# A decoder layer with a mixture of experts: routing a tile ahead, moments taken in the stage before, down weights loaded early, loop bodies of twelve

### What is the reference?

```python
x = x + attn(_layernorm(x), ...)
x = x + xattn(_layernorm(x), ctx, ...)
x = x + ffn(_layernorm(x), gate_w, W1, W2, W3, Ws1, Ws2, Ws3)

def _gate(xt, gate_w):                       # 4 groups of 4 experts
    scores = sigmoid(xt @ gate_w.T)
    group_scores = scores.reshape(T, 4, 4).max(-1)
    gmask = one_hot(top_k(group_scores, 2)[1], 4).sum(1)
    masked = (sg * gmask[:, :, None]).reshape(T, 16)
    idx = top_k(masked, 4)[1]
    w = take_along_axis(scores, idx, -1)
    return w / w.sum(-1, keepdims=True), idx

def ffn(x):
    g = silu(h1) * h3 * combine[:, :, None]  # each token in its 4 experts, INNER = 176
    y = einsum('tei,edi->td', g, W2)
    z = (silu(xt @ Ws1.T) * (xt @ Ws3.T)) @ Ws2.T    # shared experts, inner 352
    return y + z
```

### What was edited?

- Moments: `bn_stats` and `bn_aggr` of x2 are taken by VectorE in cross attention, once for each 128 rows, kept in a tile `moments`, and no longer taken for each tile in `route_stage`, which works out all 32 scales in one go (`scales`).
- Routing: tile 0 is routed fully ahead of the loop. In the loop the logits, the choice, the weights and the places of tile s+1 stand among the shared chunks of tile s. The logits are taken with the gate weights as the stationary side (16 x 512) and turned back by `turn_e`. There are three row and slot buffers in place of two.
- x2 is copied into the first sum a tile at a time from SyncE's queue, in place of one transfer from ScalarE's.
- Down weights: `raw_down` lies over buffers of the routing that are free by then, is loaded in 4 transfers near the end of `route_stage`, and is split at the beginning of `pair_stage`, the low part by VectorE alone in place of VectorE and GpSimd. TensorE waits for it ahead of the first down product.
- Bodies of 12 tiles in place of 8. The number of sums becomes a constant, 2.

```diff
-UNITS = 8
+UNITS = 12
+SUMS = 2
+ROWS = 3
@@ route_stage, sync
+            def start_sums(t):
+                part = slice(t * TILE, (t + 1) * TILE)
+                sp.dma_start(sums[0][part, :], x2[part, :]).then_inc(S["x_copied"], 16)
...
             for t in range(NT):
                 if t + 2 < NT:
                     load_x(t + 2)
+                start_sums(t)
...
+            sp.wait_ge(S["h_ready"], SHARED_CHUNKS * (NT - 1))
+            sp.wait_ge(S["xn_ready"], NT)
+            sp.wait_ge(S["route_step"], NT * ROUTE_STEPS)
+            for t in (NT - 3, NT - 2):
+                sp.wait_ge(S[f"sent{t % ROWS}"], (t // ROWS + 1) * JT * TOP * 16)
+            for n in range(4):
+                part = slice(n * 4 * DOWN_COLS, (n + 1) * 4 * DOWN_COLS)
+                sp.dma_start(raw_down[:, part], down_src[:, part]).then_inc(S["down_raw_in"], 16)
@@ route_stage, tensor
             turn(0)
             logits(0)
+            turn_e(0)
+            places(0)
             for s in range(NT):
                 hidden(u)
-                places(s)
+                if r < NT:
+                    turn(r)
                 if s > 0:
-                    down(u - 2)
                     down(u - 1)
                 hidden(u + 1)
+                if r < NT:
+                    logits(r)
+                down(u)
+                if r < NT:
+                    turn_e(r)
                 hidden(u + 2)
-                if s + 1 < NT:
-                    turn(s + 1)
-                down(u)
-                if s + 1 < NT:
-                    logits(s + 1)
+                down(u + 1)
+                if r < NT:
+                    places(r)
@@ route_stage, scalar
-            act.dma_start(sums[0][0:TOKENS, :], x2).then_inc(S["x_copied"], 16)
@@ route_stage, vector
-            moments(0)
+            scales()
             turn(0)
+            rank_groups(0)
             choose(0)
+            weigh(0)
+            find_places(0)
             for s in range(NT):
                 gated(u)
-                find_places(s)
+                if r < NT:
+                    turn(r)
                 if s > 0:
                     g_low(u - 1)
-                if s + 1 < NT:
-                    moments(s + 1)
+                g_low(u)
+                if s > 0:
+                    for n in range(1 + 2 * s, 3 + 2 * s):
+                        split(n)
                 gated(u + 1)
-                g_low(u)
+                if r < NT:
+                    rank_groups(r)
+                g_low(u + 1)
+                if r < NT:
+                    choose(r)
                 gated(u + 2)
-                g_low(u + 1)
-                if s + 1 < NT:
-                    turn(s + 1)
-                    choose(s + 1)
-                for n in range(SHARED_CHUNKS + 2 * s, SHARED_CHUNKS + 2 * s + 2):
-                    split(n)
+                if r < NT:
+                    weigh(r)
+                    find_places(r)
@@ pair_stage, sync
-            for e in range(EXPERTS):
-                if e >= 4:
-                    done = "down_lo_done_pool" if e - 4 in BY_POOL else "down_lo_done"
-                    sp.wait_ge(S[done], lows_before(e - 4) + 1)
-                sp.dma_start(stage[e % 4], down_src[:, e * DOWN_COLS:(e + 1) * DOWN_COLS]).then_inc(down_in[e % 4], 16)
             first = values(tile_row[0:1, 0:UNITS])
-            sp.wait_ge(S["down_lo_done"], EXPERTS - len(BY_POOL))
-            sp.wait_ge(S["down_lo_done_pool"], len(BY_POOL))
@@ cross_stage, vector
+            def statistics(wait, base, u):
...
+                dve.bn_stats(x2_stats[j][:], res[j][:]).then_inc(S["stats_ready"], 1)
+            def aggregate(wait, base, u):
...
+                dve.bn_aggr(x2_mean_var[j][:], x2_stats[j][:]).then_inc(S["aggr_ready"], 1)
...
+                dve.tensor_copy(dst.rearrange("p o m -> p (o m)"), x2_mean_var[j][:]).then_inc(S["moments_ready"], 1)
             steps(dve, [(maxima, SCORES, 0), (maxima, SCORES, 1), (shifted, MAX), (turn_o, NORMALISE), (values, VALUES), (maxima, SCORES, 2), (maxima, SCORES, 3),
-                        (project, PROJECT), (project_ct, CT)])
+                        (project, PROJECT), (project_ct, CT), (statistics, CT), (aggregate, CT)])
```

More of the change, by code:

```diff
@@ L71, in rsqrt_steps @@
         step(dve.scalar_tensor_tensor(y, scratch, 1.5, y, ALU.add, ALU.mult))
+KEPT = {}
 def constant_tiles(nc, ctx, names, args):
     tiles = {n: ctx.enter_context(nc.sbuf_tensor(n + "_sb", list(args[n].shape), args[n].dtype)) for n in names}
-    return tiles, [(tiles[n][:], args[n]) for n in names]
+    loads = [(tiles[n][:], args[n]) for n in names]
+    if names is EXPERT_CONSTANTS:
+        KEPT["moments"] = ctx.enter_context(nc.sbuf_tensor("moments", [P, TOKENS // P, 2], F32))
+    tiles["moments"] = KEPT["moments"]
+    return tiles, loads
 EXPERT_CONSTANTS = ["gate_w", "route_f32", "route_bf16"]
-ROUTE_F32 = {"token_id": JT, "spare_row": 1, "expert_no": EXPERTS, "region_row": EXPERTS, "group_before": GROUPS * GROUPS, "expert_upto": EXPERTS * EXPERTS, "tile_no": 2, "packed": 2 * 2 * (BODIES + 1)}
+ROUTE_F32 = {"token_id": JT, "spare_row": 1, "expert_no": EXPERTS, "region_row": EXPERTS, "group_before": GROUPS * GROUPS, "expert_upto": EXPERTS * EXPERTS, "tile_no": 2, "packed": 2 * WORDS * (BODIES + 1)}
 def route_const(const, name):
@@ L92, in expert_stage @@
 def expert_stage(nc, const, ident, consts_in, consts, x2, w_experts, out):
+    moments = const["moments"]
     rows = nc.dram_tensor("pair_rows", (PAD_REGION + P, ROW), F32).ap()
-    sums = [nc.dram_tensor(f"sum{i}", (TOKENS + P, D), F32).ap() for i in range(2)]
+    sums = [nc.dram_tensor(f"sum{i}", (TOKENS + P, D), F32).ap() for i in range(SUMS)]
     with ExitStack() as ctx:
@@ L106, in expert_stage, with route_stage @@
             up_lo = weights.enter_context(nc.sbuf_tensor("up_lo", [P, EXPERTS * UP_COLS], F32R))
-            route_stage(nc, const, ident, consts_in, consts, x2, w_experts, up_hi, up_lo, counts, tile_expert, tile_row, tile_words, rows, sums)
-            pair_stage(nc, const, ident, w_experts, up_hi, up_lo, tile_expert, tile_row, tile_words, rows, sums)
+            with ExitStack() as place:
+                gap = place.enter_context(nc.sbuf_tensor("gap", [P, DOWN_COLS], F32))
+                raw_down = place.enter_context(nc.sbuf_tensor("raw_down", [HALF, EXPERTS * DOWN_COLS], F32))
+            route_stage(nc, const, ident, consts_in, consts, moments, x2, w_experts, up_hi, up_lo, raw_down, counts, tile_expert, tile_row, tile_words, rows, sums)
+            pair_stage(nc, const, ident, raw_down, up_hi, up_lo, tile_expert, tile_row, tile_words, rows, sums)
         combine_stage(nc, sums, out)
-def route_stage(nc, const, ident, consts_in, consts, x2, w_experts, up_hi, up_lo, counts, tile_expert, tile_row, tile_words, rows, sums):
+def route_stage(nc, const, ident, consts_in, consts, moments, x2, w_experts, up_hi, up_lo, raw_down, counts, tile_expert, tile_row, tile_words, rows, sums):
     with ExitStack() as ctx:
@@ L119, in sem @@
             return ctx.enter_context(nc.semaphore(name))
+        pad = sb("pad_row", [P, ROW])
+        gate_hi = sb("gate_hi", [P, KD * EXPERTS], F32R)
+        gate_lo = sb("gate_lo", [P, KD * EXPERTS], F32R)
+        BLOCKS = NT * JT
+        var = sb("var3", [P, BLOCKS])
+        rstd = sb("rstd3", [P, BLOCKS])
+        scratch = sb("scratch3", [P, BLOCKS])
+        shift = sb("shift3", [P, BLOCKS])
+        tiles_i = sb("tiles_i", [P, EXPERTS], I32)
+        tiles = sb("tiles", [P, EXPERTS])
+        ends = sb("ends", [P, EXPERTS])
+        x_in = [sb(f"x_in3_{i}", [P, JT, D]) for i in range(2)]
+        xt_hi = [sb("xt_hi3_0", [P, KD, TILE], F32R)]
+        xt_lo = [sb("xt_lo3_0", [P, KD, TILE], F32R)]
+        row = {i: sb(f"row{i}", [P, JT, ROW]) for i in ((NT - 2) % ROWS, (NT - 3) % ROWS)}
+        e_exp = sb("e_exp", [EXPERTS, TILE])
+        chosen = sb("chosen", [P, JT * TOP * EXPERTS])
+        placed = sb("placed", [P, JT * TOP * EXPERTS])
+        picked = sb("picked", [P, JT * TOP * EXPERTS])
+        greater = sb("greater", [P, JT * GROUPS * GROUPS])
+        equal = sb("equal", [P, JT * GROUPS * GROUPS])
+        e_neg = sb("e_neg", [P, JT * EXPERTS])
+        score = sb("score", [P, JT * EXPERTS])
+        masked = sb("masked", [P, JT * EXPERTS])
+        place = sb("place", [P, JT * EXPERTS])
+        group_max = sb("group_max", [P, JT * GROUPS])
+        rank = sb("rank", [P, JT * GROUPS])
+        top = sb("top", [P, JT, 8])
+        top_at = sb("top_at", [P, JT, 8], U32)
+        load = sb("load", [P, JT * EXPERTS], BF16)
+        tile_load = sb("tile_load", [P, EXPERTS])
+        weight = sb("weight", [P, JT * TOP])
+        weight_sum = sb("weight_sum", [P, JT])
+        slot_f = sb("slot_f", [P, JT * TOP])
+        spacer = sb("spacer", [P, P])
+        reach = sb("reach", [P, EXPERTS * EXPERTS])
+        z = sb("z", [P, JT, D])
```

(138 more changed lines are left out.)

112 lines of the change are left out of this document (58 added, 54 removed).

### Where does the old version spend its time?

How to read it: one execution, slowest core, us unless ns; L and a number is a source line. 1 busy time by engine, 2 the same in 40 slices (tenths; PEclk the granted TensorE clock), 3 DMA queues, 4 the chain that set the end, 5 groups by cost and what they waited for, 6 DMA issues and landing times. The chain is left out here.

```text
span 2045.2 us, 51133 instructions
## 1 busy us (share of the span) xinstructions
PE 1644.0 (80%) x15230; PEld 1308.0 (64%) x15294; DVE 1460.6 (71%) x5379; ACT 1118.0 (55%) x3148; POOL 1123.0 (55%) x1701
## 2 busy tenths in 40 slices
PE   6688888888789858888888888837787649999990
PEld 4576766767667745555555555526666549998990
DVE  2679898888988847777777777717656447777772
ACT  2576766666667626666666767622232245555550
POOL 0556656566566525666666666624454436666661
PEclk9899999999999968999999999957777769999995
DMA  6100001101000010000000000042333447777767
GB/s 171 41 12 12 32 12 44 32 12 33 30 25 22 22 50 17 29 31 31 31 27 25 31 31 31 26 162 91 121 131 121 150 113 115 117 114 117 115 107 264
DMA packets 104847, 137.74 MB, mean 67 GB/s; under 512 B 12432, under 2 KB 91152, under 8 KB 104432
## 3 DMA queue, kind: packets, MB, share of 16 engines
q1 hardware_dynamic: 74496, 85.16, 13.9%
q0 software_dynamic: 28416, 40.46, 10.8%
q10 hardware_dynamic: 1808, 10.49, 1.3%
HBM read 76.28 MB, written 63.98 MB: 69 GB/s over the span
## 5 line engine op out<-in xcount | busy, mean ns | idle before, releaser
L1951 POOL TENSOR_SCALAR_AFFINE_SELECT probs<-probs 128x254 f32<-128x254 f32 (+1 forms) x1024 | 326.2, 355 | 235.8 <-ACT probs L1909 233.5
L2017 DVE CUSTOM_DVE_ANT_0 banded<-s_q,band_sb 128x192 f32<-128x192 f32 x1024 | 304.7, 353 | 127.4 <-PE s_q L1795 127.3
L815 POOL DMA_INDIRECT sum<-ring,pair_at x144 | 224.6, 1560 | 124.4 <-issue 55.9
L1447 ACT ACTIVATE prob<-s_ps,shift 128x64 f32<-128x64 f32 x512 | 153.0, 325 | 205.8 <-DVE shift L1541 205.8
L1909 ACT ACTIVATE probs<-s_k 128x384 f32<-128x384 f32 x512 | 223.1, 488 | 67.5 <-PE s_k L1800 59.1
L438 POOL DMA_INDIRECT pair_rows<-row,slot x128 | 126.6, 989 | 126.5 <-DVE slot L529 89.8
L1466 POOL TENSOR_TENSOR prob_n<-prob,row_sum 128x512 f32<-128x512 f32 x64 | 69.1, 1080 | 206.9 <-DVE row_sum L1546 206.9
L1795 PE MATMUL s_q<-qk 32*128 32x192 f32 x1024 | 123.5, 318 | 67.4 <-DVE q L2023 49.2
L1795 PEld LDWEIGHTS s_q<-qk 32*128 32x128 f32 x1024 | 80.4, 190 | 137.9 <-DVE row_max L2017 84.6
L1373 PE MATMUL u_ps<-prob_t,kv_tok 64*64 64x64 f32 x2048 | 89.7, 228 | 64.9 <-issue 37.8
L1905 ACT ACTIVATE qk<-qk_ps,one_row_sb 128x512 fp32r<-128x512 f32 x128 | 88.0, 688 | 94.1 <-PE qk_ps L1757 93.7
(11 more groups left out here) (273 smaller groups left out, 5455.8 us busy)
## 6 DMA issues: line engine op xcount, KB each, us to landing
ring<-pair_rows SPq DMA_DIRECT2D x144, 132.5 KB
x_in<-x SPq DMA_DIRECT2D x16, 512.0 KB, 4.8
w_stage<-w_experts SPq DMA_DIRECT2D x16, 352.0 KB, 3.3
x_res<-x SPq DMA_DIRECT2D x8, 512.0 KB, 3.8
x<-x_sb SPq DMA_DIRECT2D x8, 512.0 KB, 2.9
xn<-xn_sb SPq DMA_DIRECT2D x8, 512.0 KB, 2.9
res<-x SPq DMA_DIRECT2D x32, 128.0 KB, 2.0
enc<-ctx_in SPq DMA_DIRECT2D x32, 128.0 KB, 2.4
```

What stands on the lines that cost most here:

```text
L815: pool.indirect_dma_start(sums[u % 2], bass.IndirectOffsetOnAxis(ap=pair_at[:, u % UNITS:u % UNITS + 1], axis=0), y[u % RING], None, compu ...
L1447: last = act.activation(prob[u % 2][:, c], s_ps[:, c], ACT.Exp, scale=ATT_SCALE, bias=shift[u % 2][:, b:b + 1], accum_out=row_sum[u % 2][: ...
L1951: last = pool.affine_select(part, part, [[0, 2], [step, count]], ALU.is_ge, zero, base=least, channel_multiplier=-step)
L2017: last = dve.tensor_tensor_reduce(banded[h % 2][:, c], s_ps[h % 2][:, c], mask_in[:, c], scale=1.0, scalar=MASKED, op0=ALU.add, op1=ALU.ma ...
```

### What were the times without the change?

| what | value |
| --- | --- |
| time, median of 3 (lowest to highest) | 2029.15 us (2028.64 to 2033.62) |
| the profiled execution: its time / its span | 2047.06 / 2045.2 us |
| TensorE busy, share of the span | 1644.0 us, 80% |
| VectorE busy | 1460.6 us, 71% |
| ScalarE busy | 1118.0 us, 55% |
| GpSimd busy | 1123.0 us, 55% |
| mean granted TensorE clock | 0.906 |
| routing | about 1350 to 1637 us of the span |
| pairs | about 1660 to 1998 us of the span |

### Did it help?

The edit cost 0.69% of the run time.

The changed kernel takes 2046.17 us (median of 6 runs, 2040.07 to 2049.68), the kernel before 2032.51 us beside it (6 runs): a ratio of 1.0069, 95% interval 1.0051 to 1.0087. It is slower by 0.7%.

What follows compares the result with a forecast made beforehand. The order of work was taken to set the routing's pace, with GpSimd's 20.6 us a tile as the floor. Terms -51 - 12 + 8 - 12 - 3 + 10 = -60 gave 1969 us, 5 us more gained 1964 us, range 1932 to 2000.

Steps and rivals of the forecast that it cites:

- a routing that gains 51 to 56 us: Routing of eight 512-token tiles: from about 29.4 to 23 us a tile, 51 us gained, plus 5 us at the last tile.
- 4 us at its start: Start of the expert part: x2 copy cut into tiles gives back about 12 us, exposed routing of tile 0 takes 8.
- 12 us before the pairs: Between routing and pairs: down weights loaded ahead leave only 16 splits, about 11 us, so 12 us are gained.
- 3 us by longer bodies: Pairs: bodies of twelve tiles save 3 us of loop ends.
- the price of the moments in cross attention: Cross attention: about 0.8 us of VectorE for each of 32 pairs, 26 us if all counted; 10 us taken.
- A wait of 23.3 us in 120 us: Cross attention: VectorE's wait for scores, taken as idle time into which some of the moments' work fits.
- 5 more for the last tile: End of routing: the last tile's routing and scatters end earlier, before the shared work does; 5 us more gained.
- the moments' leaving: Routing: moments leave VectorE, the statistics alone 15 x 0.41 us and more; one reason for 23 us a tile.
- The strongest way to the other side: Engines wait on longer in-order lists, tiles stay 29 us, moments cost 26 us, smaller gains 19 us: 2036 us; slower 0.06.

### Why was the prediction wrong?

Forecast was 1964 us, by a routing that gains 51 to 56 us, 4 us at its start, 12 us before the pairs, 3 us by longer bodies, and a loss of 10 us in cross attention. The kernel takes 2046 us.

The main cause: the moments that moved into cross attention. Added alone to the kernel before, they took it from 2029.5 to 2112.8 us; taken out of the changed kernel again, with the routing taking its own, it went to 2003.7 us; put where VectorE waits anyway, it went to 1963.7 us.

- The step that failed is the price of the moments in cross attention: "some of it fits into idle time; I take 10 us", with 26 us as the most it could be. They cost 78 us against the stage without them (649.8 against 571.8 us by the traces, from the first to the last matmul of the scores), and 68 us against the profiled execution of before (581.4 us). Two things were missing. First, the price was counted by VectorE's busy time, 0.8 us a block; but the three instructions depend on each other and stood in a row, and VectorE stood waiting for its own results in between, so its list was held up for 1.3 us. Of the idle time only 0.31 us lay at this place, between the residual sum and the next maxima, and the moments made late the maxima that TensorE's next scores hang on, by 1.1 us in one block and 1.5 us in the next. A wait of 23.3 us in 120 us says that there is room, not that there is room at this place. Second, one of TensorE's pauses in each block grew from 0.8 us to between 1.1 and 1.3 us, and with its end the granted clock fell from 1.00 to 0.50 (from 2.4 to 1.2 GHz) for some 3.5 us. With the pause filled by repeated matmuls and VectorE's list untouched, the clock stayed at 1.00 and the kernel took 1995.5 us in place of 2046.2 us. By that run the hold-up of VectorE's list costs 38.7 us and the fallen clock 39.3 us (cross attention took 610.5 us with the pause filled, 649.8 us in the changed kernel, 571.8 us without the moments). The Trainium skill, on the page "TensorE: Matmul & The Clock Gate", section "What's actually happening", has it that "the default state is throttled, and activity releases the throttle", and the page's section "A second HAM failure mode: psum-queue depth-cycling" tells of a kernel in which TensorE pauses briefly between groups of matmuls, often enough for the clock to go back and forth. This case's traces agree in kind: a mean of 0.91 between 1200 and 1300 us with the longer pauses, 1.00 without them.
- The routing was right in kind, and its total in size: the shared matmuls of eight tiles went from 251.0 to 194.6 us, 56.4 us against 51 forecast and 5 more for the last tile. The parts differ: by the starts of ScalarE's copies of the results (`z`), one for each tile, a tile went from 29.2 to 23.8 us, so that seven tiles gained 38 us where 23 us a tile would have given 45, and the stretch up to the first copy gained 19 us. GpSimd's wait for the slots, the places that it scatters rows to, fell from 49.9 us in 160 us to 14.9 us in 150 us. Part of this gain is the moments' leaving: with the routing taking its own again the shared matmuls took 215.5 us, 21 us more, and the stretch ahead of them 8 us more. The prediction named the moments' leaving as one reason of the gain and gave it no price. So moving them was worth 29 us to the routing and cost 78 us in cross attention.
- The start (cutting the copy of x2 into tiles, less the routing of tile 0 ahead of the loop) gained 10.8 us by the trace, not the 4 that came of 12 less 8. With the moments back in the routing it gained 2.4 us, so most of the 10.8 is the moments' leaving too.
- The gap before the pairs shrank by 5.9 us, not 12. The sixteen splits of the down weights were counted at 11 us and took 12.6 us; what was not counted is that they begin only 12.5 us after the last shared matmul. The weights had been asked for some 35 us earlier, from 1609.5 us on, and ScalarE begins the splits at 1644.07 us. What holds their start back (the kernel lets the pairs begin only when SyncE has seen the padding, the last stored tile, the copies and the scatters land) was not tried.
- Bodies of twelve were to save 3 us. The pairs took 3.4 us more, and 3.5 to 4.4 us more in the three other kernels with bodies of twelve. ScalarE now waits 77.9 us (between 1700 and 1990 us) for landed scatters (the first row below), where it waited 11.8 us; why was not tried.

```profile
ACT ring L834 <- DMA sum<-ring,pair_at: 77.9, 86, 2.0
POOL sum L854 <- ACT ring L834: 65.4, 84, 1.4
```

With the moments spread over places where VectorE waits anyway the kernel took 1963.7 us. That this is the forecast of 1964 us is in part luck: there the moments cost nothing where 10 us had been put against them, the start gained 10.9 us in place of 4, the gap before the pairs 6.1 us in place of 12, and the pairs took 4.4 us more in place of 3 less.

The strongest way to the other side was named as 2036 us, with the moments at 26 us and the tiles unchanged at 29 us. It came out on that side by another road: the tiles were faster and the moments cost three times the 26 us.

### What carries over to other kernels?

Work added to an engine with idle time is free only at the place in its list where it idles; price it by how long the list is held up, own waits of dependent instructions included (1.3 us here for 0.8 us of work), and by who waits for what stands behind it. Spread a chain of small dependent instructions over several steps of the pipeline: the same three instructions cost 78 us in a row and nothing apart. Where TensorE runs at full clock with pauses in every step, look at what a longer pause does to the granted clock: here it doubled the price.

### What did the runs show of the hardware?

- Between 1200 and 1300 us TensorE ran at a granted clock of 1.00 where its longest pauses were two of 0.8 us in each block of about 18 us, and at a mean of 0.91 where one of 1.1 to 1.3 us came in each block of about 20 us: half speed for some 3.5 us from the end of each such pause. The longer pause is not the only way to it: the kernel before had two falls of some 7 us between 900 and 1100 us (mean 0.97), and no pause in the 20 us ahead of them was over 0.8 us. Why it fell there and not in the other blocks is open.
- Repeated, useless matmuls made a kernel faster: 2046.2 to 1995.5 us.
- Three dependent VectorE instructions of 0.43, 0.18 and 0.17 us took 1.3 us in a row, from the end of the instruction ahead of them to the end of the last, as each waited for the one before.
